# Identity products in TensorE's waits around the stage boundaries of a two-layer graph network

### What does this kernel compute?

```python
N = 1250; D = 768
# first network: three attention layers side by side, 4 heads of 192
def gat_conv(x, src, dst, W, a_src, a_dst, b):
    h = (x @ W).reshape(N, H, C)
    as_n = (h * a_src).sum(-1)
    ad_n = (h * a_dst).sum(-1)
    e = jax.nn.leaky_relu(as_n[src] + ad_n[dst], NEG_SLOPE)
    m = jax.ops.segment_max(e, dst, num_segments=N)
    p = jnp.exp(e - m[dst])
    s = jax.ops.segment_sum(p, dst, num_segments=N)
    alpha = p / (s[dst] + 1e-16)
    out = jax.ops.segment_sum(alpha[:, :, None] * h[src], dst, num_segments=N)
    return out.reshape(N, H * C) + b
x1 = jax.nn.relu(x @ W_ah + b_ah)
xs = [jax.nn.relu(gat_conv(x1, src, dst, W, a_s, a_d, b)) for W, a_s, a_d, b in (...)]
y = jax.nn.relu(jnp.concatenate(xs, axis=1) @ W_out + b_out)
x = _layernorm(x + y)
# second network: one such layer with 4 heads of 512, elu, one with 1 head of 768
h = jax.nn.elu(_gat_layer(x, src, dst, W1, a1_src, a1_dst, b1, 4, 512, True))
out = _gat_layer(h, src, dst, W2, a2_src, a2_dst, b2, 1, 768, False)
x = _layernorm(x + out)
```

### What does the change do?

A helper multiplies the 128 x 128 fp32 identity by itself `n` times into a PSUM region. It is called nine times in six functions, 160 products in all. The regions are overwritten by the next real use, or not used again. Where a region could still be read, TensorE first waits for the semaphore that says that it has been.

```diff
--- before.py
+++ after.py
@@ -89,6 +89,12 @@
 
     for rows in (slice(0, 112), slice(112, T)):
         eng.dma_start(out[rows], in_[rows]).then_inc(sem, 16)
+
+
+def keep_busy(nc, ident, out, n):
+
+    for _ in range(n):
+        nc.tensor.matmul(out, ident[:, 0:out.shape[0]], ident[:], start=True, stop=True)
 
 
 class Chain:
@@ -500,6 +506,7 @@
                 turn_row(2 * b + 1)
                 if b + 1 < NB:
                     turn_x(b + 1, 1)
+            keep_busy(nc, ident, p_count[:, 0, 0:128], 8)
 
 
 def first_head_of_layer0(core):
@@ -1040,6 +1047,7 @@
         def _(pe):
             nc.tensor.sem_inc(p_used, 2 * NT)
             nc.tensor.sem_inc(turned, CW)
+            keep_busy(nc, ident, p_t[:, 0, 0:128], 17)
 
             def turn(i, c):
                 if c:
@@ -1079,7 +1087,7 @@
             every_iteration(pe, body)
             for c in range(CW):
                 turn(ITERS - 1, c)
-
+            keep_busy(nc, ident, p_o[:, 0, 0:128], 6)
 
 
 def project_layer1(nc, core, xT, x2_rows, w, wa, h_rows, score_rows, col_src, u_col, v_col):
@@ -1582,6 +1590,7 @@
 
         @block.tensor
         def _(pe):
+            keep_busy(nc, core.ident, p_o[:, 7, 0:128], 17)
             pe.wait_ge(ones_set, 2)
 
             def bank_is_free(n, c):
@@ -1624,6 +1633,8 @@
                 if s == 0:
                     last = sum_weights(g, n, s, w)
                 last.then_inc(p_used, 1)
+            pe.wait_ge(left, (ENDS - 1) * CW)
+            keep_busy(nc, core.ident, p_o[:, bank(ENDS - 2, CW - 1), 0:128], 40)
 
 
 def room_of_projection(core):
@@ -1849,6 +1860,7 @@
 
         @block.tensor
         def _(pe):
+            keep_busy(nc, core.ident, p_y[:, 1, 0, 0:128], 7)
             for n, (t, kh) in enumerate(PIECES):
                 if kh == 0 and t >= 2:
                     pe.wait_ge(y_left, 2 * (t - 1))
@@ -1863,6 +1875,8 @@
                             last = nc.tensor.matmul(p_y[:, t % 2, half, 0:CW], fp[:, n % 2, kk, :], wp[:, k, cols],
                                                     start=(k == 0 and j == 0), stop=(k == KO - 1 and j == 2))
                 last.then_inc(piece_used, 1)
+            pe.wait_ge(y_left, 2 * (NT - 1))
+            keep_busy(nc, core.ident, p_y[:, NT % 2, 0, 0:128], 28)
 
 
 def project_out_layer1(nc, core, turned_rows, w, out_rows, bias, wa2, score_rows, col_src, uv_next):
@@ -2087,6 +2101,7 @@
 
         @block.tensor
         def _(pe):
+            keep_busy(nc, core.ident, p_y[:, 1, 0:128], 11)
             pe.wait_ge(wa_steps, 2)
             for m in range(2 * ALL):
                 half, n = divmod(m, ALL)
@@ -2337,6 +2352,7 @@
                                             start=False, stop=True, skip_group_check=True)
                 last.then_inc(sums_ready, 1)
 
+            keep_busy(nc, core.ident, p_o[:, 7, 0:128], 26)
             pe.wait_ge(ones_set, 1)
             for s in range(NT):
                 pe.wait_ge(h_split, s + 1)
```

### What does the profiler show before the change?

The page is one execution under the profiler, slowest core; times in us unless marked ns, Lnnn a source line. Parts: engine busy times, 40 slices in busy tenths (PEclk is TensorE's granted clock), DMA queues, the critical chain, the costliest instruction groups (busy, mean ns, idle before and its releaser), DMA issues. The chain is left out here.

```text
span 1970.5 us, 30337 instructions
## 1 busy us (share of the span) xinstructions
PE 1822.9 (93%) x11217; PEld 1758.0 (89%) x11217; DVE 1447.5 (73%) x2478; ACT 1020.0 (52%) x1620; POOL 136.4 (7%) x131
## 2 busy tenths in 40 slices
PE   6999999995999999997999899969999997999898
PEld 4777779995999999997999799969999996999798
DVE  6877749998989889893546549547888886256756
ACT  3555522214888898874211222257788875232633
POOL 5010022110000000000011111100000000000000
PEclk9999989997999999997999999989999998999899
DMA  4111154446274354446654466471442406644302
GB/s 123 52 57 53 40 157 122 123 109 153 70 191 106 89 133 101 104 98 176 199 169 142 137 189 199 135 201 57 126 135 68 137 27 176 170 119 130 103 9 79
DMA packets 181466, 234.73 MB, mean 119 GB/s; under 512 B 76102, under 2 KB 154288, under 8 KB 181083
## 3 DMA queue, kind: packets, MB, share of 16 engines
q1 hardware_dynamic: 173215, 205.31, 37.8%
q0 software_dynamic: 7216, 24.91, 4.4%
q10 hardware_dynamic: 902, 2.72, 0.5%
HBM read 167.89 MB, written 65.00 MB: 118 GB/s over the span
## 5 line engine op out<-in xcount | busy, mean ns | idle before, releaser
L1620 PE MATMUL p_o<-p_hi,h_parts 125*128 125x416 f32 (+1 forms) x960 | 282.9, 356 | 21.6 <-DVE p_lo L1554 15.4
L1070 PE MATMUL p_o<-first_room,p 125*125 125x193 f32 x1200 | 202.7, 330 | 13.4 <-DVE p L1026 10.5
L1070 PEld LDWEIGHTS p_o<-first_room,p 125*125 125x125 f32 x1200 | 198.0, 190 | 14.9 <-issue 14.5
L1620 PEld LDWEIGHTS p_o<-p_hi,h_parts 125*128 125x128 f32 x960 | 181.7, 189 | 27.7 <-issue 15.5
L1070 PE MATMUL p_o<-h_in,p 125*125 125x193 f32 x1200 | 198.1, 327 | 0.8 <-ACT res L957 0.8
L1070 PEld LDWEIGHTS p_o<-h_in,p 125*125 125x125 f32 x1200 | 196.0, 188 | 2.3 <-ACT res L957 1.2
L737 DVE CUSTOM_DVE_ANT_0 max_junk<-src_row,G 125x1250 bf16<-125x1250 f32 x120 | 186.1, 1618 | 10.7 <-DMA src_row<-score_rows 10.0
L1021 DVE TENSOR_TENSOR e<-e 125x1250 f32<-125x1250 f32 x120 | 174.3, 1452 | 20.2 <-ACT e L983 20.1
L836 PE MATMUL p_h<-pw_hi,x1T 128*125 128x384 f32 x720 | 186.4, 340 | 0.0
L1026 DVE SCALAR_TENSOR_TENSOR p<-e,CT 125x1250 f32<-125x1250 f32 x120 | 175.3, 1461 | 4.1
L1356 PE MATMUL p_h<-pw_hi,x2T 128*125 128x256 f32 (+1 forms) x960 | 173.1, 282 | 0.0
(11 more groups left out here) (253 smaller groups left out, 3834.9 us busy)
## 6 DMA issues: line engine op xcount, KB each, us to landing
f_raw<-turned SPq DMA_DIRECT2D x40, 500.0 KB, 8.6
h_rows<-h_out SPq DMA_DIRECT2D x32, 560.0 KB
h_parts<-h_rows SPq DMA_DIRECT2D x40, 448.0 KB
turned<-tail_room SPq DMA_DIRECT2D x18, 625.0 KB, 7.1
G<-turned SPq DMA_DIRECT2D x20, 562.5 KB
h_rows<-h_out SPq DMA_DIRECT2D x24, 424.4 KB
first_room<-in_w_gat POOLq DMA_DIRECT2D x36, 192.0 KB, 2.9
first_room<-in_w_gat SPq DMA_DIRECT2D x6, 1152.0 KB
```

The source lines that it names most:

```text
L1070: last = nc.tensor.matmul(p_o[:, b, n * 256:n * 256 + C0 + 1], p[:, g % RING, d * T:(d + 1) * T], h_in[hh][:, s, 0:C0 + 1], start=(s == 0 ...
L1620: last = nc.tensor.matmul(p_o[:, bank(n, c), 0:w], h[:, s, kind, cols].bitcast(F32R), pp[:, g % RING, 0:w], start=(s == 0 and j == 0), sto ...
```

### How long did it take before?

| | before |
|---|---|
| time, median of three runs | 1971.34 us |
| time of the profiled execution | 1972.25 us |
| its span | 1970.5 us |
| TensorE matmuls busy | 1822.9 us (93%) |
| VectorE busy | 1447.5 us (73%) |
| ScalarE busy | 1020.0 us (52%) |
| mean granted TensorE clock | 0.966 |
| mean DMA rate | 119 GB/s |

### What was predicted before the run?

TensorE was taken to bound nearly all stages, its granted clock being what changes. Gains of 2.3 + 1.7 + 2.8 + 2.2 + 1.9 = 10.9 us, less about 2, left 9: 1962.5 us, 8 times in 10 between 1957.5 and 1969.0.

### Faster or slower?

The edit hardly moved the run time (-0.23%).

The changed kernel took 1970.05 us (median of 11 runs, 1964.58 to 1973.94) beside 1972.41 us for the kernel before (11 runs, 1966.87 to 1977.35). The ratio is 0.9977 with a 95% interval of 0.9968 to 0.9986: 4.5 us faster, between 2.8 and 6.3. (The two medians by themselves differ by 2.4 us; the single runs of a kernel scatter by 9 to 11 us, so the ratio with its interval is the figure to go by.) Repeated later beside other kernels, it was 0.9972 (0.9962 to 0.9983). The forecast was 1962.5 us, 8.8 us faster, and the time lies above its range.

The account below looks back on a forecast made before the run.

Parts of the forecast that it names:

- half of each low stretch: Five stage starts: half of the work done at half speed comes back if the added matmuls raise the clock, 10.9 us.
- the price of a call: Each added product: an estimated 0.21 us at the high clock level, twice that at the low level.
- The overrun that was named as the way to a slower kernel: Blocks of 40 and 28 calls delay the next loads about 3 us each; about 1977 us; slower by over 0.2%: 0.08.
- the projection of layer 0, 2.3 us foreseen: Window from 250 us: 4.6 us of work at half speed, of which 2.3 us comes back.
- TensorE bounds this stage: Nearly all stages: TensorE sets the time, busy 10.00 of 10 us in full stretches.
- the aggregation of layer 0, 1.7 us foreseen: Window from 480 us: 3.4 us of work at half speed, of which 1.7 us comes back.
- the first output projection, 2.8 us foreseen: Window from 910 us: 5.6 us of work at half speed, of which 2.8 us comes back.
- the six products behind the transposes of layer 0: Six calls behind layer 0's last transposes, with the fuller clock meeting weights arriving by DMA, take back about 2 us.
- the aggregation of layer 1: Window from 1310 us: 4.4 us of work at half speed, of which 2.2 us comes back.
- the last aggregation, 1.9 us foreseen: Window from 1840 us: 3.8 us of work at half speed, of which 1.9 us comes back.
- nothing from the last output projection: Its boundary: no gain, since an earlier start only lengthens a 2.7 us wait for f some 27 us later.

### Why was the prediction half right?

**The main cause.** The forecast took half of each low stretch as won, in five stages, because TensorE was busy there. The kernel gained in two. In the other three TensorE soon meets another engine or a load that comes at its own time, and what it wins ahead of that place it waits longer there: in the aggregation of layer 0 the work behind the first such wait began 36.21 us into the stage with the low start and with the high one. The 8 products behind the first stage and the 17 ahead of the aggregation of layer 1 carry the gain; the other seven places, 135 of the 160 products, alone made the kernel 1.0009 times as long (0.9996 to 1.0022), although they held the mean granted clock at 0.977 where it had been 0.966. The two alone made it 0.9984 (0.9970 to 0.9997), at a mean clock of 0.967. The whole change, 0.9977 and 0.9972 in two measurements, lies somewhat below the two parts together (0.9993); the intervals just about allow this, and whether the places also help one another stays open. By the stages of the traces the two gains come to about 6 us (4 and 1.8), more than the 4.5 us of the whole change and the 3.2 us of the two places alone. The traced executions of the kernels that have both places took from 0.2 us more to 4.8 us less than the median of their kernel, so the traces may well show the gain too large.

**Right: the clock and the price of a call.** The clock was 1.00 in all five stretches of the first trace (at the start of the last aggregation only in two of four traces), and a product cost 0.228 us where 0.21 had been estimated. The overrun that was named as the way to a slower kernel came in one place only: before the last output projection TensorE began its work 15.15 instead of 14.41 us behind the end of the stage before in two traces of the changed kernel and 14.94 with the two gaining places left out. In these three traces the clock was low for 3.4 us around the 11 products there; in the other two traces with the same products it was not, and TensorE began at 14.42 us.

**Mis-sized, and in part by another way than forecast: the projection of layer 0, 2.3 us foreseen, about 4 in the traces.** From the end of the first stage to the transposes behind VectorE's last maximum it took 220.91 and 218.85 us in two traces without the 8 products there (219.60 in a third, with seven other places filled), and 214.37 to 216.18 in five traces with them. That TensorE bounds this stage was wrong: its products end 207.1 us behind its first matmul before and 207.3 us after. VectorE sets the end. From its first maximum to TensorE's transpose behind the last one it is 189.6 to 189.7 us in every trace, and the first maximum waits for the score rows, which TensorE has computed, ScalarE has copied, and two transfers have brought to memory and back. The kernel before (ScalarE's copy, the issues of a load of weights and of the row loads, the first maximum; in brackets the idle time ahead and what ended it):

```profile
261.93 1.31 ACT L769 ACTIVATE score_rows_in<-p_r 24x418 f32<-24x418 f32 x3 [1.32 <-PE p_r L814]
...
266.68 0.37 SPq L655 DMA_DIRECT2D first_room<-in_w_gat  x1
...
268.03 1.80 ACTq L91 DMA_DIRECT2D src_row<-score_rows  x4
...
276.84 1.46 DVE L737 CUSTOM_DVE_ANT_0 max_junk<-src_row,G 125x1250 bf16<-125x1250 f32 x1 [10.04 <-DMA src_row<-score_rows]
```

and after:

```profile
256.82 2.13 ACT L773 ACTIVATE pw_hi<-first_room 128x2304 fp32r<-128x2304 f32 x1 [2.32 <-DMA first_room<-in_w_gat]
258.85 1.29 ACT L776 ACTIVATE score_rows_in<-p_r 24x418 f32<-24x418 f32 x3
...
264.45 1.61 ACTq L91 DMA_DIRECT2D src_row<-score_rows  x4
...
264.89 0.37 SPq L662 DMA_DIRECT2D first_room<-in_w_gat  x1
...
269.48 1.46 DVE L744 CUSTOM_DVE_ANT_0 max_junk<-src_row,G 125x1250 bf16<-125x1250 f32 x1 [4.47 <-DMA src_row<-score_rows]
```

TensorE's matmuls for the scores end 10.2 instead of 12.8 us behind the first one, but ScalarE is then still rounding weights, and its copy starts only 1.3 us sooner (11.69 instead of 13.02 us). The larger part is the order of two loads. Before, the row loads are issued 1.35 us behind a load of weights of 1152 KB; after, 0.44 us ahead of it. In all three traces without the 8 products they come behind it, by 0.8 to 1.35 us, and the first maximum starts 25.9 to 27.9 us behind the stage's first matmul; in all five with them they come ahead of it, by 0.4 to 4.2 us, and it starts at 21.3 to 23.1 us; counted from the start of ScalarE's copy it is 12.9 to 14.9 and 10.2 to 11.5 us. An early copy alone does not bring this order: with seven other places filled the copy started at 11.69 us as well, and the first maximum at 26.55. No run changed the order by itself, so that it makes the difference is read from the eight traces and not shown by an experiment.

**Wrong: the aggregation of layer 0, 1.7 us foreseen, none measured.** The stage took 416.88 to 416.97 us in seven of eight traces, whether it began at a clock of 0.84 or 1.00. TensorE meets ScalarE at the first switch of heads, 36.21 us into the stage in both kernels, and the wait there grew from 0.81 to 3.30 us. ScalarE works behind VectorE's sums there. The low stretch was also longer than forecast, 5.1 us and not 3.4, since the window read for it began 1.7 us into the stage; it made no difference. In the eighth trace the clock fell behind this wait and the stage took 418.64 us.

**Wrong: the first output projection, 2.8 us foreseen, none measured.** The weights come by DMA, are rounded and split, and TensorE, with its clock up, waited for them three times, 3.4 us in all, 1.7 of it at the start. The stage took 192.16 to 193.11 us in three traces without the calls ahead of it and 192.35 to 196.74 with them. That the weights would take something back was foreseen, but at 2 us together with the six products behind the transposes of layer 0; those cost at most 0.2 us (7.29 instead of 7.11 us from the last transpose to the next stage's first product). Inside the stage TensorE waited for the weights for 1.7 us in this trace and for 2.5 to 3.6 in the four others with the calls, against 0 to 0.8 without them, and in two of the others the clock fell behind such a wait, for 3.4 and 6.8 us. In the first trace about 1 us of what was foreseen is left without an explanation.

**Right in kind and size: the aggregation of layer 1.** 2.2 us foreseen; 331.25, 331.10 and 332.00 us without its 17 products, 329.33 to 329.56 in five traces with them, 1.8 us. TensorE is busy in all of the 10 us behind the start, and its waits for banks later in the stage grew only from 6.1 to 6.4 us in all, so the time won is kept. The stage follows its low stretch: 331.10, 331.25 and 332.00 us with 3.9, 4.4 and 6.0 us of it, 329.4 with none.

**Wrong: the last aggregation, 1.9 us foreseen, none kept.** Of four traces with 26 products ahead of it, two had the clock up at its start and two had it low within the first 1.5 us, although the products ended 2.2 us ahead of the first real one in a trace of either kind. A high clock at the start won 1.7 us up to the middle of the stage, where TensorE waits 2.09 us for VectorE (that wait ends 56.44 instead of 58.17 us into the stage). This wait and the next long one, before:

```profile
1903.01 0.75 PE L2328 MATMUL p_ol<-h_hi_l,p_hi_l 125*125 125x256 f32 x3 [2.09 <-DVE h L2257]
...
1909.90 0.62 PE L2328 MATMUL p_ol<-h_hi_l,p_hi_l 125*125 125x256 f32 x3 [1.61 <-DVE p_lo_l L2233]
```

and after, with the 10.24 us of low clock that begin 1.03 us behind the first:

```profile
1894.00 0.59 PE L2343 MATMUL p_ol<-h_hi_l,p_hi_l 125*125 125x256 f32 x3 [2.09 <-DVE h L2272]
...
1896.26 1.00 PE L2343 MATMUL p_ol<-h_hi_l,p_hi_l 125*125 125x256 f32 x3 [0.85 <-DVE h L2272]
...
1900.89 1.00 PE L2343 MATMUL p_ol<-h_hi_l,p_hi_l 125*125 125x256 f32 x3 [0.43 <-DVE p_lo_l L2248]
...
1895.03:1905.27 10.24, 8.96 (x41) 8.35 (x40) 10.17 (x18) 4.25 (x6) 0.00 (x0) 0.50 0.00 0
```

From the first wait to the last one it is 6.89 us in both, since VectorE sets it. The 3.4 us of low clock of the kernel before lie inside this stretch and cost nothing; the 10.24 us reach beyond it, and from the first wait on this trace lost 2.0 us (60.17 against 58.22). With and without the products the stage took 115.3 to 118.2 and 116.0 to 116.4 us.

**Right: nothing from the last output projection.** It took 177.8 us before and 177.39 in the second trace of the change; the 174.61 of the first didn't come again, and 179.63 came without any product there. So the 7.0 us between the two profiled spans are not the gain.

**The clock as the Trainium skill has it.** Its page "TensorE: Matmul & The Clock Gate", in the section "Part 1: The HAM clock gate (the "warmup" mystery)", says that the moment of the rise depends on where the first matmul falls, and that it differs from run to run of one kernel. The traces agree: in the kernel before the clock rose 5.1 us behind the first product of the aggregation of layer 0 in one trace and 3.8 us in the other. Its fall varied too: behind the same 26 products the mean clock was 1.00 in 10 us of one trace and 0.83 in another. The section "HAM oscillation — how this bites in real kernels" describes bursts of matmuls that begin cold behind each wait for data and names a penalty of half the throttled time. The aggregation of layer 1 gave back nearly half of its low stretch (4.4 us low, 1.8 won); for TensorE's own work half was the upper bound here, and the aggregation of layer 0 gave nothing of 5.1 us.

### What carries over to other kernels?

A low clock costs its half only where TensorE goes on to be the one that is waited for: follow the work from the cold start to the next place where TensorE meets another engine or a load, and if that comes at the same distance from the start with either clock, nothing is to be had. The best place for such products is ahead of a short piece of TensorE's work on which another engine's long chain hangs, even if the stage seems to be TensorE's by its busy share. Look there at what stands between the two as well: here another engine swallowed half of the 2.6 us won, and about 3 us went with the order of two loads. Read more than one trace before a microsecond is put down to a change: stages with the same code differed here by up to 6 us.

### What did the runs show of the hardware that was not expected?

- Behind the same wait of 2.09 us in the last stage TensorE ran low for 3.4 us in five traces, for 6.8 us in one and for 10.2 us in two. In the three with the longer stretch the clock fell 1.0 to 1.4 us behind the end of the wait (in the five others from 0.2 us ahead of it to 0.3 behind), and a second wait of 0.85 to 0.96 us and a third of 0.43 us followed.
- The clock can fall while TensorE works: in the first trace of the changed kernel it was 1.00 for the 1.03 us behind the end of that wait, with TensorE busy in all of them, and then 0.50.
- The mean granted clock says little of the time: 0.977 with a ratio of 1.0009, 0.967 with 0.9984.
